# Eight-core GRU and mixture-of-experts kernel: the opening transfers cut and reordered, work of the opening moved between engines and ahead, some waits taken out

## Chip, cores and metric

One Trainium2 chip, all 8 cores, each with 4 of the 32 batch rows. The metric is the device time in microseconds of the slowest core; lower is better.

## The reference

Input `x` is 32 x 128 x 128 (batch, time, channel), `cond` is the initial state, 32 x 128.

```python
def step(H, xs):                       # a GRU, scanned over the 128 time steps
    Z = sigmoid(xz + H @ Whz.T + bhz)  # xz = x @ Wxz.T + bxz, likewise xr, xh
    R = sigmoid(xr + H @ Whr.T + bhr)
    H_tilda = tanh(xh + (R * H) @ Whh.T + bhh)
    H_new = Z * H + (1.0 - Z) * H_tilda
    return H_new, H_new @ Whq.T + bhq
x = x + GRU(x, h0=cond)
# mixture of experts on every token: 8 experts, 2 chosen, one shared
s = sigmoid(x @ router_w.T + cond @ router_t_w.T); top 2 of s + router_bias
x = x + (shared(x) + sum of gate_e * expert_e(x)) / 3
```

## The kernel before

**Layout.** The 128 channels lie on the partitions, the tokens of a core (4 rows of 128 time steps) on the free axis. Two rows make a chunk of 256 columns.

**The recurrence by sweeps.** The GRU isn't stepped through time. A sweep takes the states of the last sweep at all 128 steps, computes gates and candidates from them with whole matmuls, and then solves the linear recurrence `H = Z*H_prev + (1-Z)*cand` by one scan along time on VectorE. There are 15 sweeps over 4 rows; one row of one sweep is an *item*, 60 in all, item 0 to 59. Items 0 to 3 use the inputs alone. The states of items up to 27 are kept in 16 bits and their matmuls run in 16 bits ("round" items); from item 32 the candidates and from item 36 the gates are computed from fp32 states and weights ("full" items), which takes two passes of TensorE for each matmul. A check at the end asks whether the states have settled; a fallback that is not taken here follows.

**One item on the engines.** TensorE: the R gate (`gate_of_item(R)`, which waits for the row's state of the last sweep), the Z gate, and the candidate of the item before (`cand_of_item(item - 1)`, which waits for the reset product). Between them `seed` puts inputs and biases of the coming sweep into the PSUM bank of a chunk. ScalarE: the candidate of `item - 2` (L646), the R gate (L640), the Z gate (L643). VectorE: `weigh_of(item - 2)` (L766, `update = (z - 1) * cand`), `reset_of_item(item)` (L762, `reset = r * state`), `scan_of(item - 2)` (L770). Each engine has its instructions in one fixed order and they meet by semaphores. One wait rides on an instruction; a second wait ahead of it is an instruction of its own in the engine's queue.

**Side work laid between the items by tables of item numbers.** `exact_cand_input(c)` (L385, fp32 input projection of a chunk, `EXACT_CAND`), `keep_high(c)` on ScalarE (L661, its result with the bias as a rounded fp32, `KEEP_HIGH`), `subtract_high(c)` on TensorE and `keep_low(c)` on ScalarE (L666, the rest), then `exact_gate_input` (L398, `EXACT_GATE`) and `keep_gate` (L671, `KEEP_GATE`): the fp32 input projections that the full items need.

**The opening.** SP's queue loads x of chunk 0, x of chunk 1 and `w_rec`, waits for `w_rec` and then loads the weights of the experts. ScalarE's queue loads `w_in` (the three 128 x 128 input weights and two sets of biases, 195.0 KB) and `small` (initial states, a bias, router biases and indices). Meanwhile TensorE runs 72 small matmuls (`keep_warm`). VectorE rounds x to 16 bits and adds the biases (L753), ScalarE rounds the Z and H parts of `w_in` (L626), GpSimd the R part (L993), then builds three bias diagonals (L996), and only then rounds `w_rec` (L998 to L1000). TensorE: inputs of Z, H and R of chunk 0, 6 small matmuls, inputs of Z, H and R of chunk 1, biases of R, and then the items.

**The turn to the experts.** After item 59, `read_out_row(1)`, 10 small matmuls (`WARM_TURN`), `router(turn, 0)` (L503, for rows 0 and 1), then the hidden layers (L492) and the rest of the mixture of experts.

Of the kernel before, what the change touches and what calls it, by code (L numbers as in the profile page):

```python
# [20 lines left out]
ALU = mybir.AluOpType  # L21
# [29 lines left out]
GATE_PIECES = [(gate, b) for gate in (R, Z) for b in range(B)]  # L51
EXACT_CAND = {4: 0, 6: 1}
KEEP_HIGH = {6: 0, 8: 1}
SUBTRACT_HIGH = {8: 0, 9: 1}
KEEP_LOW = {9: 0, 11: 1}
EXACT_GATE = dict(zip((10, 11, 12, 14, 18, 20, 22, 26), GATE_PIECES))
KEEP_GATE = dict(zip((17, 19, 21, 25, 29, 31, 32, 33), GATE_PIECES))


WARM_UP, WARM_WAIT, WARM_TURN = 72, 6, 10  # L60
WARM_COLS = 64
# [13 lines left out]

S_COND = 0
S_BHQ = S_COND + B
S_RBIAS = S_BHQ + 1
# [5 lines left out]
W_BIAS_REC = W_BIAS_IN + GATES  # L84
W_IN_END = W_BIAS_REC + GATES


def gru_moe_program(nc: bass.Bass, x_t, w_in, w_rec, w_moe, small, selectors, out_t):
    with ExitStack() as ctx:
# [93 lines left out]

        small_loaded, w_in_loaded, w_rec_loaded, moe_loaded = sem("small_loaded"), sem("w_in_loaded"), sem("w_rec_loaded"), sem("moe_loaded")
        x_loaded = [sem(f"x_loaded{c}") for c in range(CHUNKS)]
# [111 lines left out]
        @block.sync  # L297
        def _(sp):
            sp.dma_start(tokens(x_sb, 0), tokens(x_t, 0)).then_inc(x_loaded[0], 16)
            sp.dma_start(tokens(x_sb, 1), tokens(x_t, 1)).then_inc(x_loaded[1], 16)  # L300
            sp.dma_start(w_rec_sb[:, :], w_rec).then_inc(w_rec_loaded, 16)
            sp.wait_ge(w_rec_loaded, 16)
            sp.dma_start(moe_w[:, :], w_moe).then_inc(moe_loaded, 16)
            sp.dma_start(sel_sb[:, :, :], selectors).then_inc(moe_loaded, 16)

            def store(turn):
                for b, count in ((0, CB), (B - 2, 1), (B - 1, 1)):
                    sp.wait_ge(final_done, turn * B + b + count)
# [12 lines left out]
        @block.tensor  # L321
        def _(pe):
# [44 lines left out]
            add_input(H, 0).then_inc(first_done, 1)  # L367
            pe.wait_ge(w_in_r_rounded, 1)
            add_input(R, 0)
            keep_warm(banks[6], WARM_WAIT)  # L370
            pe.wait_ge(x_rounded, 2)
            add_input(Z, 1).then_inc(first_done, 1)
            add_input(H, 1).then_inc(first_done, 1)
            add_input(R, 1)

# [31 lines left out]
            def seed_cand(item, full):  # L407

                if item + B >= ITEMS or next_full(item) != full:
                    return  # L410
                pe.wait_ge(cand_done, item + 1)
                if full:
                    pe.wait_ge(cand_low, chunk_of(item) + 1)
                    seed_exact_cand(chunk_of(item))
                else:
                    seed(H, chunk_of(item))
# [81 lines left out]

            def router(turn, c):
                for n in range(CB):  # L500
# [4 lines left out]
                mm.then_inc(scores_done, 1)  # L505

# [57 lines left out]
            def experts(turn):  # L564
# [49 lines left out]
        def _(act):  # L614
            act.dma_start(w_in_sb[:, :], w_in).then_inc(w_in_loaded, 16)
            act.dma_start(small_sb[:, :], small).then_inc(small_loaded, 16)

# [59 lines left out]
            for c in range(CHUNKS):  # L677
                first_z(c, c * CB, CB)
                first_cand(c, c * CB, CB)
            for item in range(B, ITEMS + 2):  # L680
                if item > B + 1:
# [4 lines left out]
                if item < ITEMS:  # L686
                    if not keeps_reset(item):
                        act.wait_ge(r_pre, r_swept(item))
                        r_gate(item % B, r_of(item)).then_inc(r_done, 1)
                    if item in KEEP_HIGH:  # L690
                        keep_high(KEEP_HIGH[item])
                    if item in KEEP_LOW:
# [50 lines left out]
        def _(dve):  # L743
# [3 lines left out]
            def round_x(c):  # L747
# [4 lines left out]
            dve.wait_ge(w_in_loaded, 16)  # L752
            dve.tensor_tensor(bias_sum[:, :], w_in_sb[:, W_BIAS_IN:W_BIAS_REC], w_in_sb[:, W_BIAS_REC:W_IN_END],  # L753
                              ALU.add).then_inc(bias_ready, 1)
            round_x(1)
            dve.wait_ge(small_loaded, 16)

            cond = small_sb[:, S_COND:S_COND + B].rearrange("p (b t) -> p b t", t=1)
            dve.tensor_scalar(update[:, :, 0:1], cond, -1.0, None, ALU.mult)

# [17 lines left out]
            def residual_row(b):  # L778

                dve.wait_ge(y_done, b + 1)  # L780
                dve.scalar_tensor_tensor(out=row_tokens(x1, b), in0=row_out[b], scalar=small_sb[:, S_BHQ:S_BHQ + 1],
# [201 lines left out]
        def _(pool):  # L983
# [7 lines left out]

            pool.wait_ge(w_in_loaded, 16)
# [8 lines left out]

            pool.wait_ge(small_loaded, 16)
            pool.wait_ge(moe_loaded, 32)
            cond = small_sb[:, S_COND:S_COND + B].rearrange("p (b e) -> p b e", e=1)
            of_router = moe_w[:, W_ROUTER_T:W_ROUTER_T + E].rearrange("p (b e) -> p b e", b=1)
# [65 lines left out]
```

## Time and profile before

| what | value |
|---|---|
| three runs | 74.01 us median (73.05 to 74.18) |
| the profiled execution | 73.14 us |
| its span, slowest core (core 7) | 71.3 us |
| spans of the other cores | 70.4 to 70.9 us |
| granted TensorE clock, mean of a core | 0.998 to 1.000 |
| busy shares: TensorE, VectorE, ScalarE, GpSimd | 93%, 80%, 74%, 13% |
| bytes moved | 2.10 MB |

The span is the time from the first to the last instruction of the slowest core; the 1.8 us beside it lie outside. Busy shares are means over stages of different kinds, so each stage has to be read by itself. Times in rows are us from the start of the span of the core that is named.

### The profile page before, as it was taken

Reading aid. Unit: us, or ns where it says so; the run is one execution under the profiler, and the core shown is the slowest. Engines: PE = TensorE matmul, PEld = TensorE weight load, DVE = VectorE, ACT = ScalarE, POOL = GpSimd, SP = SyncE. Lnnn points to the kernel's source line nnn. Section 1 sums busy time; section 2 is a strip of 40 time slices with the busy share of each in tenths; the row PEclk is TensorE's granted clock in tenths of the full one; section 3 lists DMA queues with packets and bytes.
Section 4 is the critical chain, followed back from the end, with each engine's and each line's share of the span. In section 5 each row is a group of like instructions: output and inputs, shape, how many; then the busy total and the mean of one; then the engine's idle time right before and its main releaser. Section 6 shows DMA issues by size and latency. Waiting matters only on the chain.

```text
span 71.3 us, 1887 instructions; the slowest of 8 cores (70.4 to 71.3 us)
## 1 busy us (share of the span) xinstructions
PE 66.5 (93%) x566; PEld 56.6 (79%) x566; DVE 56.9 (80%) x238; ACT 52.9 (74%) x221; POOL 9.5 (13%) x20
## 2 busy tenths in 40 slices
PE   5979899999999989999999999999999999999960
PEld 5966467777786756899999999999978888668950
DVE  0023989999999999999999999999992699987630
ACT  0726799999999999999999999999833595260000
POOL 6329501000000000000000000000007970000000
PEclk9999999999999999999999999999999999999999
DMA  0673950000000000000000000000000000000031
GB/s 0 146 243 61 308 208 2 0 9 0 0 0 9 0 0 0 0 0 0 5 9 0 0 5 0 0 0 0 9 0 0 5 0 0 0 0 0 9 107 40
DMA packets 1342, 2.10 MB, mean 29 GB/s; under 512 B 284, under 2 KB 1204, under 8 KB 1332
## 3 DMA queue, kind: packets, MB, share of 16 engines
q1 hardware_dynamic: 1044, 1.74, 7.9%
q10 hardware_dynamic: 288, 0.24, 1.0%
q8 instruction: 5, 0.08, 0.4%
q14 instruction: 5, 0.04, 0.2%
HBM read 1.71 MB, written 0.26 MB: 28 GB/s over the span
## 4 chain that ended last, share of the span: by engine, by line
PE 59%; DVE 20%; issue 6%; DMA 6%; ACT 5%; DVEq 1%; ACTq 0%
PE bank L324 36%; PE bank L492 10%; DVE state_round L770 7%; DVE update L766 7%; DMA w_in_sb<-w_in 6%; DVE reset_round L762 6%; PE bank L554 5%; PE bank L547 3%; PE bank L531 1%; PE bank L503 1%; ACT cand L646 1%; ACT z_gate L643 1%; ACT r_round L640 1%; PE bank L385 1%; ACT cand L634 1%
## 5 line engine op out<-in xcount | busy, mean ns | idle before, releaser
L766 DVE SCALAR_TENSOR_TENSOR update<-z_gate,cand 128x128 f32<-128x128 f32 x60 | 16.6, 280 | 1.8 <-ACT cand L634 1.1
L646 ACT ACTIVATE cand<-bank 128x128 f32<-128x128 f32 x56 | 15.8, 283 | 1.1 <-PE bank L324 0.8
L324 PE MATMUL bank<-state_full,w_rec_sb 128*128 128x128 f32 x96 | 16.0, 289 | 0.0
L643 ACT ACTIVATE z_gate<-bank 128x128 f32<-128x128 f32 x56 | 16.0, 286 | 0.0
L770 DVE TENSOR_TENSOR_SCAN state_round<-z_gate,update 128x129 f16<-128x129 f32 x32 | 13.6, 428 | 0.0
L324 PE MATMUL bank<-state_round,w_rec_round 128*128 128x128 f16 x60 | 12.5, 221 | 0.8 <-DVE state_round L770 0.3
L324 PEld LDWEIGHTS bank<-state_full,w_rec_sb 128*128 128x128 f32 x96 | 12.5, 190 | 0.4
L324 PE MATMUL bank<-x_round,w_in_round 128*128 128x256 f16 x44 | 11.6, 283 | 0.5 <-ACT w_in_round L626 0.5
L324 PE MATMUL bank<-reset_full,w_rec_sb 128*128 128x128 f32 x56 | 11.3, 284 | 0.2
L324 PE MATMUL bank<-ones_round,bias_diagonal 128*128 128x256 f16 x44 | 11.3, 272 | 0.0
L770 DVE TENSOR_TENSOR_SCAN state_full<-z_gate,update 128x129 f32<-128x129 f32 x24 | 10.1, 421 | 0.0
L656 ACT ACTIVATE bank<-in_full 128x256 f32<-128x256 f32 x24 | 9.4, 390 | 0.0
L324 PEld LDWEIGHTS bank<-state_round,w_rec_round 128*128 128x128 f16 x60 | 5.6, 96 | 4.6 <-ACT r_round L640 1.2
L324 PEld LDWEIGHTS bank<-reset_full,w_rec_sb 128*128 128x128 f32 x56 | 8.5, 190 | 0.6 <-ACT cand L646 0.5
L640 ACT ACTIVATE r_full<-bank 128x128 f32<-128x128 f32 x28 | 7.9, 281 | 0.2
L762 DVE TENSOR_TENSOR reset_full<-r_full,state_full 128x128 f32<-128x128 f32 x24 | 7.0, 290 | 1.2
L492 PE MATMUL bank<-x,moe_w 128*128 128x256 f32 x32 | 7.6, 384 | 0.0
L640 ACT ACTIVATE r_round<-bank 128x128 f16<-128x128 f32 x24 | 6.8, 283 | 0.5 <-PE bank L324 0.5
L1009 POOL TENSOR_TENSOR change<-state_end,state_full 128x516 f32<-128x516 f32 x1 | 1.3, 1277 | 42.3 <-DVE state_end L770 42.3
L492 PEld LDWEIGHTS bank<-x,moe_w 128*128 128x128 f32 x32 | 5.9, 190 | 0.7
L324 PE MATMUL bank<-reset_round,w_rec_round 128*128 128x128 f16 x28 | 6.2, 222 | 0.1
L762 DVE TENSOR_TENSOR reset_round<-r_round,state_round 128x128 f16<-128x128 f16 x28 | 6.1, 219 | 0.0
(100 smaller groups left out, 104.6 us busy)
## 6 DMA issues: line engine op xcount, KB each, us to landing
moe_w<-w_moe SPq DMA_DIRECT2D x1, 968.0 KB
x_sb<-x_t SPq DMA_DIRECT2D x2, 128.0 KB, 3.9
w_in_sb<-w_in ACTq DMA_DIRECT2D x1, 195.0 KB, 4.1
w_rec_sb<-w_rec SPq DMA_DIRECT2D x1, 192.0 KB, 4.1
out_t<-out_sb SPq DMA_DIRECT2D x1, 128.0 KB, 1.8
out_t<-out_sb SPq DMA_DIRECT2D x2, 64.0 KB, 1.6
small_sb<-small ACTq DMA_DIRECT2D x1, 34.5 KB, 4.2
sel_sb<-selectors SPq DMA_DIRECT2D x1, 24.0 KB
```

The lines of the kernel that those rows point to most:

```text
L324: return pe.matmul(dst, lhs, rhs, start=start, stop=stop, skip_group_check=True)
L492: return pe.matmul(dst, weights(col), tokens(x1, c), start=True, stop=True)
L547: pe.matmul(dst, weights(W_SW2 + n * C), hid_s[:, c, n, lo:hi], start=(n == 0), stop=False, skip_group_check=True)
L554: mm = pe.matmul(dst, weights(W_RW2 + pair * C), hid_r[:, c, pair, lo:hi], start=False, stop=(pair == PAIRS - 1), skip_group_check=True)
L640: return act.activation(row_tokens(out, b, count), bank_of(R, b, count), ACT.Sigmoid)
L643: return act.activation(z_gate[:, b:b + count, 1:SLOT], by_row(bank_of(Z, b, count)), ACT.Sigmoid)
L646: return act.activation(row_tokens(cand, b, count), bank_of(H, b, count), ACT.Tanh)
L656: act.activation(gate_bank[gate][c], tokens(in_full[:, gate, :], c), ACT.Copy).then_inc(r_seeded if gate == R else z_seeded, 1)
L762: return dve.tensor_tensor(by_row(row_tokens(out, b, count)), by_row(row_tokens(r, b, count)), states[:, b:b + count, 0:T], ALU.mult)
L766: return dve.scalar_tensor_tensor(out=update[:, b:b + count, 1:SLOT], in0=z_gate[:, b:b + count, 1:SLOT], scalar=1.0, in1=by_row(row_token ...
L770: return dve.tensor_tensor_scan(out[:, b, 0:SLOT], z_gate[:, b, :], update[:, b, :], 0.0, ALU.mult, ALU.subtract)
L1009: pool.tensor_tensor(change[:, :], state_end[:, :, :].rearrange("p b t -> p (b t)"), state_full[:, :, :].rearrange("p b t -> p (b t)"), AL ...
```

## The change

1. **Transfers.** `w_in` is split: ScalarE's queue first loads its Z and H parts with the biases and, new, the initial states (266 columns, 133.0 KB), then x of chunk 1. SP's queue loads x of chunk 0, then the R part of `w_in` (64 KB), then `w_rec`; `small` comes behind the wait for `w_rec`, and its first user (`residual_row(0)`) waits for it.
2. **Bias diagonals** are made on VectorE, behind the rounding of x, instead of on GpSimd.
3. **Opening order of TensorE.** The R input of chunk 0 comes behind the Z and H inputs of chunk 1. Both `exact_cand_input` stand between the R biases and the first item, instead of in items 4 and 6.
4. **Side work.** Both `keep_high` stand on ScalarE ahead of item 4. `subtract_high` moves from items 8 and 9 to 4 and 6, `keep_low` from 9 and 11 to 8 and 9; three of the `exact_gate_input` and two of the `keep_gate` change items.
5. **Waits.** `weigh_of` no longer waits for the Z gate, only for the candidate. `reset_of_item` waits for the R gate alone, or for the state alone in the sweep that reuses R gates. `seed_cand` drops a wait from item 32 on.
6. **The turn.** `router` of row 0 goes ahead of the small matmuls, of which 6 stay instead of 10.

```diff
-EXACT_CAND = {4: 0, 6: 1}
-KEEP_HIGH = {6: 0, 8: 1}
-SUBTRACT_HIGH = {8: 0, 9: 1}
-KEEP_LOW = {9: 0, 11: 1}
-EXACT_GATE = dict(zip((10, 11, 12, 14, 18, 20, 22, 26), GATE_PIECES))
-KEEP_GATE = dict(zip((17, 19, 21, 25, 29, 31, 32, 33), GATE_PIECES))
+SUBTRACT_HIGH = {4: 0, 6: 1}
+KEEP_LOW = {8: 0, 9: 1}
+EXACT_GATE = dict(zip((10, 11, 12, 14, 18, 22, 26, 28), GATE_PIECES))
+KEEP_GATE = dict(zip((17, 21, 25, 27, 29, 31, 32, 33), GATE_PIECES))
-WARM_UP, WARM_WAIT, WARM_TURN = 72, 6, 10
+WARM_UP, WARM_WAIT, WARM_TURN = 72, 6, 6
...
             sp.dma_start(tokens(x_sb, 0), tokens(x_t, 0)).then_inc(x_loaded[0], 16)
-            sp.dma_start(tokens(x_sb, 1), tokens(x_t, 1)).then_inc(x_loaded[1], 16)
+            sp.dma_start(w_in_sb[:, 0:Z * P], w_in[:, 0:Z * P]).then_inc(w_in_r_loaded, 16)
             sp.dma_start(w_rec_sb[:, :], w_rec).then_inc(w_rec_loaded, 16)
             sp.wait_ge(w_rec_loaded, 16)
+            sp.dma_start(small_sb[:, :], small).then_inc(small_loaded, 16)
...
             add_input(H, 0).then_inc(first_done, 1)
-            pe.wait_ge(w_in_r_rounded, 1)
-            add_input(R, 0)
             keep_warm(banks[6], WARM_WAIT)
             pe.wait_ge(x_rounded, 2)
             add_input(Z, 1).then_inc(first_done, 1)
             add_input(H, 1).then_inc(first_done, 1)
+            pe.wait_ge(w_in_r_rounded, 1)
+            add_input(R, 0)
             add_input(R, 1)
...
             add_bias(R, 1)
+            for c in range(CHUNKS):
+                exact_cand_input(c)
             pe.wait_ge(diagonal_ready, H + 1)
...
-                if item in EXACT_CAND:
-                    exact_cand_input(EXACT_CAND[item])
...
                     read_out_row(1)
+                    router(turn, 0, (0,))
                     keep_warm(banks[2], WARM_TURN)
-                router(turn, 0)
+                router(turn, 0, range(1 - turn, CB))
...
-            act.dma_start(w_in_sb[:, :], w_in).then_inc(w_in_loaded, 16)
-            act.dma_start(small_sb[:, :], small).then_inc(small_loaded, 16)
+            act.dma_start(w_in_sb[:, Z * P:], w_in[:, Z * P:]).then_inc(w_in_loaded, 16)
+            act.dma_start(tokens(x_sb, 1), tokens(x_t, 1)).then_inc(x_loaded[1], 16)
...
+            for c in range(CHUNKS):
+                keep_high(c)
             for item in range(B, ITEMS + 2):
...
+            cond = w_in_sb[:, W_COND:W_IN_END].rearrange("p (b t) -> p b t", t=1)
+            dve.tensor_scalar(update[:, :, 0:1], cond, -1.0, None, ALU.mult)
             round_x(1)
-            dve.wait_ge(small_loaded, 16)
...
+            dve.wait_ge(ident_made, 1)
+            dve.wait_ge(bias_ready, 1)
+            for gate in range(GATES):
+                dve.tensor_scalar(bias_diagonal[:, gate * P:(gate + 1) * P], ident_bf[:, :], bias_sum[:, gate:gate + 1], None, ALU.mult).then_inc(diagonal_ready, 1)
...
             def weigh_of(item):
-                dve.wait_ge(z_done, item + 1)
                 dve.wait_ge(cand_done, item + 1)
...
             def reset_of_item(item):
-                dve.wait_ge(r_done, r_swept(item))
-                dve.wait_ge(state_done, item - B + 1)
+                if keeps_reset(item):
+                    dve.wait_ge(state_done, item - B + 1)
+                else:
+                    dve.wait_ge(r_done, r_swept(item))
...
-            pool.wait_ge(bias_ready, 1)
-            for gate in range(GATES):
-                pool.tensor_scalar(bias_diagonal[:, gate * P:(gate + 1) * P], ident_bf[:, :], bias_sum[:, gate:gate + 1], None, ALU.mult).then_inc(diagonal_ready, 1)
             pool.wait_ge(w_rec_loaded, 16)
```

## Rows read from the trace of the kernel before

**Rows 1.** Span and granted clock of cores, two of eight.

```profile
core 0: 70.8 us, clock 1.000
core 7: 71.3 us, clock 1.000
```

**Rows 2.** Chain that ended last, core 7: start, us, what.

```profile
23.70 0.02 DVEq L933
...
29.40 21.86 PE bank L324 x174
```

**Rows 3.** Transfer of w_in, core 7: KB, us to landing.

```profile
w_in_sb<-w_in ACTq DMA_DIRECT2D x1, 195.0 KB, 4.1
```

**Rows 4.** Timeline of the opening, core 7: start us, us, engine, line.

```profile
4.92 0.51 ACT L626 ACTIVATE w_in_round<-w_in_sb 128x128 f16<-128x128 f32 x2 [1.71 <-DMA w_in_sb<-w_in]
...
5.38 0.80 PE L324 MATMUL bank<-x_round,w_in_round 128*128 128x256 f16 x3 [0.53 <-ACT w_in_round L626]
...
6.54 0.50 PE L324 MATMUL bank<-x_round,w_in_round 128*128 128x256 f16 x3
...
6.88 0.67 PE L324 MATMUL bank<-ones_round,bias_diagonal 128*128 128x256 f16 x4
...
7.96 0.65 PE L385 MATMUL bank<-x_sb,w_in_sb 128*128 128x256 f32 x2
...
8.08 0.28 ACT L640 ACTIVATE r_round<-bank 128x128 f16<-128x128 f32 x1 [0.31 <-PE bank L324]
...
8.71 0.28 ACT L640 ACTIVATE r_round<-bank 128x128 f16<-128x128 f32 x1 [0.18 <-PE bank L324]
...
9.02 0.23 DVE L762 TENSOR_TENSOR reset_round<-r_round,state_round 128x128 f16<-128x128 f16 x1
...
9.53 0.47 ACT L661 ACTIVATE in_high<-bank,bias_sum 128x256 fp32r<-128x256 f32 x1
...
9.88 0.28 ACT L643 ACTIVATE z_gate<-bank 128x128 f32<-128x128 f32 x1
```

**Rows 5.** Timeline of core 0, opening and update of item 7.

```profile
3.95 0.51 ACT L626 ACTIVATE w_in_round<-w_in_sb 128x128 f16<-128x128 f32 x2 [0.73 <-DMA w_in_sb<-w_in]
...
4.78 0.82 PE L324 MATMUL bank<-x_round,w_in_round 128*128 128x256 f16 x3
...
7.59 0.28 ACT L640 ACTIVATE r_round<-bank 128x128 f16<-128x128 f32 x1 [0.28 <-PE bank L324]
...
11.35 0.27 DVE L766 SCALAR_TENSOR_TENSOR update<-z_gate,cand 128x128 f32<-128x128 f32 x1
```

**Rows 6.** VectorE's updates on core 7: items 5, 7, 28.

```profile
10.55 0.29 DVE L766 SCALAR_TENSOR_TENSOR update<-z_gate,cand 128x128 f32<-128x128 f32 x1 [0.31 <-ACT cand L646]
...
11.94 0.26 DVE L766 SCALAR_TENSOR_TENSOR update<-z_gate,cand 128x128 f32<-128x128 f32 x1
...
26.56 0.29 DVE L766 SCALAR_TENSOR_TENSOR update<-z_gate,cand 128x128 f32<-128x128 f32 x1
```

**Rows 7.** ScalarE and VectorE about a late candidate, item 24, core 7.

```profile
22.96 0.36 ACT L671 ACTIVATE in_full<-bank,bias_sum 128x128 f32<-128x128 f32 x1
...
23.37 0.29 ACT L646 ACTIVATE cand<-bank 128x128 f32<-128x128 f32 x1
...
23.27 0.42 DVE L770 TENSOR_TENSOR_SCAN state_round<-z_gate,update 128x129 f16<-128x129 f32 x1
23.76 0.29 DVE L766 SCALAR_TENSOR_TENSOR update<-z_gate,cand 128x128 f32<-128x128 f32 x1
```

**Rows 8.** A late reset among the full items, core 7.

```profile
41.01 0.27 ACT L640 ACTIVATE r_full<-bank 128x128 f32<-128x128 f32 x1
...
41.31 0.29 DVE L762 TENSOR_TENSOR reset_full<-r_full,state_full 128x128 f32<-128x128 f32 x1
```

**Rows 9.** The turn to the experts, core 7.

```profile
52.92 0.33 DVE L781 SCALAR_TENSOR_TENSOR x<-bank,small_sb,x_sb 128x128 f32<-128x128 f32 x1
53.14 0.61 PE L503 MATMUL bank<-moe_w,x 128*128 128x8 f32 x4
```

More of the change, by code:

```diff
@@ L73 @@
 W_END = W_ROUTER_T + E
-S_COND = 0
-S_BHQ = S_COND + B
+S_BHQ = 0
 S_RBIAS = S_BHQ + 1
@@ L84 @@
 W_BIAS_REC = W_BIAS_IN + GATES
-W_IN_END = W_BIAS_REC + GATES
+W_COND = W_BIAS_REC + GATES
+W_IN_END = W_COND + B
 def gru_moe_program(nc: bass.Bass, x_t, w_in, w_rec, w_moe, small, selectors, out_t):
@@ L182, in gru_moe_program @@
         all_rows = [banks[gate * CHUNKS] for gate in range(GATES)]
-        small_loaded, w_in_loaded, w_rec_loaded, moe_loaded = sem("small_loaded"), sem("w_in_loaded"), sem("w_rec_loaded"), sem("moe_loaded")
+        small_loaded, w_in_loaded, w_in_r_loaded, w_rec_loaded, moe_loaded = sem("small_loaded"), sem("w_in_loaded"), sem("w_in_r_loaded"), sem("w_rec_loaded"), sem("moe_loaded")
         x_loaded = [sem(f"x_loaded{c}") for c in range(CHUNKS)]
@@ L412, in seed_cand @@
                 if full:
-                    pe.wait_ge(cand_low, chunk_of(item) + 1)
+                    if item < FULL_ITEM:
+                        pe.wait_ge(cand_low, chunk_of(item) + 1)
                     seed_exact_cand(chunk_of(item))
@@ L497, in read_out, with router @@
                 add(by_row(out_ps[c]), weights(W_Q), rows(state_end, c, 1, SLOT), stop=True).then_inc(y_done, CB)
-            def router(turn, c):
-                for n in range(CB):
+            def router(turn, c, only=range(CB)):
+                for n in only:
                     b = c * CB + n
@@ L504, in router @@
                                    skip_group_check=True)
-                mm.then_inc(scores_done, 1)
+                if CB - 1 in only:
+                    mm.then_inc(scores_done, 1)
             def shared_hidden(turn, c, n):
@@ L689, in _ @@
                         r_gate(item % B, r_of(item)).then_inc(r_done, 1)
-                    if item in KEEP_HIGH:
-                        keep_high(KEEP_HIGH[item])
                     if item in KEEP_LOW:
@@ L752, in _ @@
             dve.wait_ge(w_in_loaded, 16)
-            dve.tensor_tensor(bias_sum[:, :], w_in_sb[:, W_BIAS_IN:W_BIAS_REC], w_in_sb[:, W_BIAS_REC:W_IN_END],
+            dve.tensor_tensor(bias_sum[:, :], w_in_sb[:, W_BIAS_IN:W_BIAS_REC], w_in_sb[:, W_BIAS_REC:W_COND],
                               ALU.add).then_inc(bias_ready, 1)
+            cond = w_in_sb[:, W_COND:W_IN_END].rearrange("p (b t) -> p b t", t=1)
+            dve.tensor_scalar(update[:, :, 0:1], cond, -1.0, None, ALU.mult)
             round_x(1)
-            dve.wait_ge(small_loaded, 16)
-            cond = small_sb[:, S_COND:S_COND + B].rearrange("p (b t) -> p b t", t=1)
-            dve.tensor_scalar(update[:, :, 0:1], cond, -1.0, None, ALU.mult)
+            dve.wait_ge(ident_made, 1)
+            dve.wait_ge(bias_ready, 1)
+            for gate in range(GATES):
+                dve.tensor_scalar(bias_diagonal[:, gate * P:(gate + 1) * P], ident_bf[:, :], bias_sum[:, gate:gate + 1], None, ALU.mult).then_inc(diagonal_ready, 1)
             def reset_state(b, states, r, out, count=1):
@@ L778, in residual_row @@
             def residual_row(b):
+                if b == 0:
+                    dve.wait_ge(small_loaded, 16)
                 dve.wait_ge(y_done, b + 1)
@@ L990, in _ @@
             pool.tensor_scalar(ident_minus[:, :], ident_bf[:, :], -1.0, None, ALU.mult).then_inc(ident_rounded, 1)
-            pool.wait_ge(w_in_loaded, 16)
+            pool.wait_ge(w_in_r_loaded, 16)
             pool.tensor_copy(w_in_round[:, 0:Z * P], w_in_sb[:, 0:Z * P]).then_inc(w_in_r_rounded, 1)
-            pool.wait_ge(bias_ready, 1)
-            for gate in range(GATES):
-                pool.tensor_scalar(bias_diagonal[:, gate * P:(gate + 1) * P], ident_bf[:, :], bias_sum[:, gate:gate + 1], None, ALU.mult).then_inc(diagonal_ready, 1)
             pool.wait_ge(w_rec_loaded, 16)
@@ L1000, in _ @@
             pool.tensor_copy(w_rec_round[:, H * P:], w_rec_sb[:, H * P:]).then_inc(w_rec_h_rounded, 1)
-            pool.wait_ge(small_loaded, 16)
+            pool.wait_ge(w_in_loaded, 16)
             pool.wait_ge(moe_loaded, 32)
-            cond = small_sb[:, S_COND:S_COND + B].rearrange("p (b e) -> p b e", e=1)
+            cond = w_in_sb[:, W_COND:W_IN_END].rearrange("p (b e) -> p b e", e=1)
             of_router = moe_w[:, W_ROUTER_T:W_ROUTER_T + E].rearrange("p (b e) -> p b e", b=1)
@@ L1040 @@
     shared = {
-        "w_in": side_by_side(arr(L0_cond_Wxr).T, arr(L0_cond_Wxz).T, arr(L0_cond_Wxh).T,
-                             np.stack([arr(L0_cond_bxr), arr(L0_cond_bxz), arr(L0_cond_bxh)], axis=1),
-                             np.stack([arr(L0_cond_bhr), arr(L0_cond_bhz), arr(L0_cond_bhh)], axis=1)),
         "w_rec": side_by_side(arr(L0_cond_Whr).T, arr(L0_cond_Whz).T, arr(L0_cond_Whh).T),
@@ L1055, in inputs_of @@
             "x_t": np.ascontiguousarray(arr(x)[own].transpose(2, 0, 1).reshape(C, N)),
+            "w_in": side_by_side(arr(L0_cond_Wxr).T, arr(L0_cond_Wxz).T, arr(L0_cond_Wxh).T,
+                                 np.stack([arr(L0_cond_bxr), arr(L0_cond_bxz), arr(L0_cond_bxh)], axis=1),
+                                 np.stack([arr(L0_cond_bhr), arr(L0_cond_bhz), arr(L0_cond_bhh)], axis=1),
+                                 arr(cond_1024)[own].T),
             **shared,
-            "small": side_by_side(arr(cond_1024)[own].T, arr(L0_cond_bhq)[:, None],
+            "small": side_by_side(arr(L0_cond_bhq)[:, None],
                                   np.tile(arr(L1_cond_router_bias), (P, B)), iota),
```

## Prediction

> **What bounds the kernel now.** I read the spans of the cores first. They differ by 0.9 us and core 7 is the slowest, so what sets core 7 apart counts as much as what all cores share [rows 1]. Then the chain that ended last, for the stages: from 29.40 us on core 7 TensorE works without a hole for 21.86 us, through the full items [rows 2], and after the turn to the experts again. Before that, the round items (to about 27.4 us) are VectorE's: its update, reset and scan follow each other every 0.655 us, a pace found between most neighbouring updates. So the time is: opening, then 24 round items at VectorE's pace, then work that TensorE alone sets. A shift won ahead of 27.4 us is carried to the end; one inside TensorE's part has to shorten TensorE's own queue.
>
> The opening is not the same on all cores. On core 7 ScalarE starts to round `w_in` at 4.92 and the first input matmul starts at 5.38 [rows 4]: it waits for the transfer, which took 4.1 us [rows 3]. On core 0 the rounding starts at 3.95, and the first input matmul still starts only at 4.78, when the 72 small matmuls are through [rows 5]. So an earlier landing is worth nothing on core 0, and at most 5.38 - 4.78 = 0.60 us on core 7.
>
> **1. Transfers.** Ahead of the matmuls stand 128.0 + 195.0 KB before, and 128.0 + 133.0 KB after. Of the 4.1 us [rows 3] at least 1 us passes before bytes move, so the saving is at most a fifth of some 3 us. I take 0.2 us for core 7, between 0 (the landing is a fixed delay) and the 0.60 above; for core 0 it is 0. The Trainium skill (DMA: Bandwidth & Descriptors, "Anatomy of one DMA") has a fixed cost of some 2 us that is mostly the receipt of the last byte, and 436 GB/s beside it; by it 62 KB less would be worth an estimated 0.14 us. Chunk 1 of x now shares its time with the R part and `w_rec`; it has to be rounded by about 5.7 us on core 0. See rival C. `small` is used first at 52.33 us and is loaded long before that.
>
> **2. Diagonals on VectorE.** No row shows this instruction there. Between 0.16 us (its sum of biases) and 0.6 us each (GpSimd's time), three take 0.5 to 1.8 us; I take 0.2 each, near its other short instructions. VectorE has nothing to do between the rounding of x (done at 5.55 on core 7) and its first update at 6.83, a hole of 1.3 us less the 0.26 us of the initial states, which move forward. So it costs 0, and at the upper end it would push the updates by up to 0.6 us. GpSimd gets free earlier, which nobody waits for.
>
> **3. The opening order.** I follow the queue to the first R gate on ScalarE.
> - Chunk 1's first input came 6.54 - 5.38 = 1.16 us behind chunk 0's first [rows 4]; without the R input between them, 0.97.
> - Then four inputs and two biases at 0.11 each (6.54 to 6.88 for three [rows 4]): 0.66.
> - Two exact projections, each of two passes. A pass at full pace is 0.22; the first of a pair took 0.27, and the pair 0.65 to the last result [rows 4]. So both hold TensorE for 0.27 + 3 x 0.22 = 0.92.
> - ScalarE's second `keep_high` starts 0.42 behind the start of the last half, that is 0.2 behind the projections' end, and holds ScalarE for 9.88 - 9.53 = 0.36 [rows 4]. Then the R gate of item 4.
>
> Core 7: 5.18 + 0.97 + 0.66 + 0.92 + 0.20 + 0.36 = 8.29, against 8.08 [rows 4]: 0.21 later, in spite of the earlier landing. Core 0: 4.78 + 0.97 + 0.66 + 0.92 + 0.20 + 0.36 = 7.89, and as inputs there are up to 0.21 apart until about 6.4 us, some 0.36 more: 8.25, against 7.59 [rows 5]: 0.66 later.
>
> What comes back: from there to the update of item 7 before took 11.94 - 8.08 = 3.86 us on core 7. The step that stands out is item 5, whose candidate waited behind the second exact projection on TensorE and a `keep_high` on ScalarE [rows 4, 6]. With both gone I add: R gate of item 5 +0.63 (8.71 - 8.08), its reset +0.31 (9.02 - 8.71), scan and update of item 4 +0.13 and +0.34; item 5's update +0.69, limited by `subtract_high` of 0.2 us that now stands on TensorE before its candidate; items 6 and 7 +0.655 each. That is 3.41 us. Item 7's update comes at 11.70 on core 7, against 11.94: **0.24 us earlier**. On core 0 it comes at 11.66 against 11.35 [rows 5]: **0.31 us later**. The side work taken out of items 8 to 11 had cover, since VectorE was the bound there.
>
> **4. Waits on VectorE.** From the update of item 7 to that of item 28 are 26.56 - 11.94 = 14.62 us [rows 6]. 21 items at 0.655 are 13.75, so 0.87 us are lost, at seven updates whose candidate was late. Item 24 shows one: a `keep_gate` of ScalarE at 22.96 pushes the Z gate and with it the candidate; that ends at 23.37 + 0.29 = 23.66, and the update starts at 23.76 [rows 7], 0.10 us later. Between them stands the separate wait, at 23.70 [rows 2]. A wait that rides on its instruction is shorter: the R gate of item 5 ends at 8.99 and its reset starts at 9.02 [rows 4], 0.03 us. So the embedded wait gives back 0.07 at each late update, and the second separate wait, for the state, another 0.025 at the reset behind it (0.21 instead of 0.18 after the update). That is 0.095 each where it was alone. Moving the `keep_gate` of item 19 away frees two late updates wholly (2 x 0.045), the one of item 27 that comes in makes a new one (0.08). I count the six that stay: 0.04 once and 0.08 five times, 0.44 in all against 0.87: **0.43 us less**, bounds 0 and 0.87. At updates whose candidate is early the separate wait passes while VectorE is busy, and nothing is won.
>
> Among the full items the same wait is there at half the updates, but the reset behind it waits for the R gate: it ends at 41.01 + 0.27 = 41.28 and the reset starts at 41.31 [rows 8]. ScalarE, kept by the refill of a bank, sets that. TensorE has no hole. I take 0; if the wait did set TensorE's pace, see rival D.
>
> The Trainium skill speaks against this part (VectorE: DVE Perf Modes, "The DRAIN you can't avoid" and "Rules for kernel authors"): chained instructions took the same time with a semaphore behind each as with one behind the last, so one should cut instructions and not semaphores. Those were semaphores that an instruction raises; the one here is an instruction of the queue with somebody late behind it. By the rule the term would be 0, which is rival B.
>
> **5. The turn.** Row 0's router matmuls (0.22 us) move into the time in which TensorE ran small matmuls, four of which go (4 x 0.03). Row 1's need VectorE's product of 52.92 + 0.33 = 53.25, so they can start at 53.29, against 53.36 now, 0.22 behind 53.14 [rows 9]: **0.08 us less**, between 0 and 0.2. Leaving small matmuls out makes no new hole, so I expect the granted clock to stay at 1.000 [rows 1].
>
> **Sum.** Core 7: -0.24 - 0.43 - 0.08 = -0.75, span 70.6. Core 0: +0.31 - 0.43 - 0.08 = -0.20, span 70.6 as well; the other cores lie between. So the slowest core gains 0.7 us: 73.14 becomes 72.4 us for the profiled execution. That one lies 0.87 us under the median of the three runs. On the scale of the median, 74.01 - 0.7 = **73.3 us**; with the bounds of the terms (-0.3 to -1.1) 72.9 to 73.7.
>
> **Rivals**, on the median's scale.
> - **B, the waits are free.** The late updates move only because ScalarE is late, and VectorE's loop makes it up anyway. For: most waits pass while VectorE is busy. Against: the 0.10 against 0.03 us. Then core 0 is the slowest with +0.31 - 0.08: span 71.0, 73.7 us. Chance 0.18.
> - **C, slower: chunk 1 of x lands late.** It was second on SP's queue; now it is second on ScalarE's, while R part and `w_rec` run beside it. `w_rec` landed at 5.8 us on core 7 and 6.3 on core 0. If x lands with it, its rounding ends at 6.6, Z of chunk 1 starts at 6.66 instead of 5.77 on core 0, and the rest follows one for one: span 70.6 + 0.9 = 71.5, 74.2 us. It decides from the point at which the rounding ends later than 5.7 us. Against: it lands 0.35 us behind `w_in` today with about the same bytes ahead. Chance 0.12.
> - **D, the full items speed up too.** Two items take 1.75 us there; TensorE's twelve passes of 0.11 and the seeds (0.25) are 1.6. If 0.07 us of each pair goes with the separate wait, 14 pairs give 1.0 us more: 72.3 us. Against: the late R gate above. Chance 0.12.
>
> **Chances.** Forecast 0.55, B 0.18, C 0.12, D 0.12, others 0.03. About 2% is what a measurement of this kernel can tell from no change, 1.5 us here. Only D reaches it, and the tail of the forecast where the slowest run before was slow by a late landing that the new order mends: 0.20 faster. Slower by 2% needs more than C gives, 0.05. The rest, 0.75, is within. The range goes a little past D and C, from 72.1 to 74.3.
>
> **What would show it.** First input matmul of the slowest core nearer to 4.78; first R gate later than before on cores like core 0 by some 0.6 us, and item 7's update by some 0.3; no separate wait ahead of updates, and 0.03 us from a late candidate to its update; items 7 to 28 in 14.2 us instead of 14.62; full items as long as before. I'm wrong if items 7 to 28 keep their 14.6 us, if the small diagonals or x hold chunk 1 up, or if the full items get shorter.

## The result, and the profile after

| what | before | after |
|---|---|---|
| ten runs each, median | 73.27 us (72.78 to 74.18) | 73.93 us (73.58 to 76.11) |
| ratio after / before | | 1.012, 95% interval 1.007 to 1.018 |
| the profiled execution | 73.14 us | 74.05 us |
| its span, slowest core | 71.3 us (core 7) | 72.2 us (core 2) |

The changed kernel is slower by 1.2%, where the forecast had it faster by 1%. The time itself, 73.93 us, lies in the range given, but only because the three runs that the forecast started from had a median 0.7 us above that of all ten. The direction was wrong. (Ratios are of executions in the faster of two states that such programs have; the profiled execution of e2 fell into the slower one, and it is read from item 59 on alone.)

The spans of three cores after [rows 1]:

```profile
core 2: 72.2 us, clock 0.988
...
core 4: 70.1 us, clock 1.000
...
core 7: 72.1 us, clock 0.993
```

Core 7 lost 0.8 us and core 4 won 0.7. A change in the compute that all cores share would not do that. So the next question is where on the way to the end the time went. First, the opening and the updates of core 7 after, start and duration in us; they answer to [rows 4, 6, 7].

```profile
4.04 0.51 ACT L629 ACTIVATE w_in_round<-w_in_sb 128x128 f16<-128x128 f32 x2 [0.82 <-DMA w_in_sb<-w_in]
...
4.70 0.57 DVE L764 TENSOR_SCALAR bias_diagonal<-ident_bf,bias_sum 128x128 f16<-128x128 bf16 x3
4.78 0.61 PE L324 MATMUL bank<-x_round,w_in_round 128*128 128x256 f16 x2
...
8.07 0.27 ACT L643 ACTIVATE r_round<-bank 128x128 f16<-128x128 f32 x1
...
11.44 0.27 DVE L771 SCALAR_TENSOR_TENSOR update<-z_gate,cand 128x128 f32<-128x128 f32 x1
...
22.68 0.29 ACT L649 ACTIVATE cand<-bank 128x128 f32<-128x128 f32 x1
...
23.00 0.29 DVE L771 SCALAR_TENSOR_TENSOR update<-z_gate,cand 128x128 f32<-128x128 f32 x1
...
25.80 0.29 DVE L771 SCALAR_TENSOR_TENSOR update<-z_gate,cand 128x128 f32<-128x128 f32 x1
```

Item 7's update comes at 11.44 (before 11.94). The candidate of item 24 ends at 22.68 + 0.29 = 22.97 and its update starts at 23.00: 0.03 us behind, as forecast, where it was 0.10 [rows 7]. Item 28's update comes at 25.80, 14.36 us after item 7's (before 14.62). Up to here everything on this core got faster (on core 0 item 7's update is 0.04 us later, 11.39 against 11.35). The long unbroken work of TensorE in the full items (chain of waits, core 7) is shorter too, 21.72 us where [rows 2] have 21.86:

```profile
28.72 21.72 PE bank L324 x174
```

Now the end of core 7. Before: VectorE's last output, and SP's issues of the three stores of the output, first start and total duration.

```profile
67.74 1.91 SPq L309 DMA_DIRECT2D out_t<-out_sb  x3
...
69.00 0.29 DVE L886 SCALAR_TENSOR_TENSOR out_sb<-bank,x 128x128 f32<-128x128 f32 x1 [0.60 <-PE bank L554]
```

After:

```profile
66.89 2.99 SPq L309 DMA_DIRECT2D out_t<-out_sb  x3
...
68.16 0.29 DVE L893 SCALAR_TENSOR_TENSOR out_sb<-bank,x 128x128 f32<-128x128 f32 x1 [0.60 <-PE bank L556]
```

The last output starts **0.84 us earlier** (forecast for this core: 0.75). But behind it come 71.3 - 69.00 = 2.3 us before and 72.1 - 68.16 = 3.9 us after. The three issues take 2.99 us in place of 1.91, and the 1.08 more is all in the third (1.41 us, before 0.33). What else ran then is seen in the DMA queues, window by window. Before, core 7, 66.0 to 68.3 us (GB/s in 40 slices; then packets, MB and share of the queue):

```profile
GB/s 0 0 0 0 0 0 0 0 0 0 0 0 0 0 0 0 0 0 0 285 0 0 0 0 0 0 0 0 0 0 0 0 0 0 0 0 0 0 0 0
...
q8 instruction: 1, 0.02, 3.0%
```

After, core 7, 67.8 to 69.6 us:

```profile
q8 instruction: 1, 0.02, 5.8%
```

Queue q8 brings instructions, 16 KB in one packet on one DMA engine. Before, it began in slice 20, at 67.12 us, was through in 1.1 us, and the first store's bytes moved only after it. After the change it began at 67.83, in the middle of the stores, took 1.67 us, and the third store's issue ended 0.38 us behind it. What stands beside the late end is a transfer that no line of the code asks for. On core 0 the issue isn't drawn out (its transfer began at 68.27, 0.1 us ahead of the third issue), and SP's final wait for the stores is longer instead, 1.3 us where it was 0.3:

```profile
SPq L319 <- DMA out_t<-out_sb: 1.3, 1, 1.3
```

All eight cores, by stages in us (median; in brackets the latest core). The tail runs from the start of the last output on VectorE to the end of the span; the last column is the number of TensorE's instructions that start ahead of its last branch, counted in the trace.

| kernel | first R gate | items 7 to 28 | 34 to 59 | last output | tail | end | TensorE's count |
|---|---|---|---|---|---|---|---|
| before | 7.60 | 14.62 | 21.88 | 68.38 (69.00) | 2.37 | 70.75 (71.33) | 1211 |
| after | 8.02 | 14.34 | 21.74 | 68.03 (68.32) | **3.92** | 71.58 (72.23) | 1191 |

TensorE runs 20 instructions fewer: 12 waits of `seed_cand` and 4 small matmuls of 2 instructions each. My theory from here on: the 16 KB transfer starts when TensorE has about 1200 instructions behind it (1194 to 1206 executed when it began, in the profiles with 1205 and more). With 1211 that point lies ahead of the stores; with 1191 it isn't reached ahead of the branch that TensorE takes at the end, so the transfer starts only behind it (1.0 to 1.7 us behind, on the eight cores), among the stores. The Trainium skill has the background (Runtime: NRT & Kernel Launch, "Instruction fetch mechanics"): instructions come in 16 KiB blocks by the engine's own DMA queue, "mostly hidden", and a taken branch whose target isn't there forces a fetch. For TensorE the size agrees with the trace (VectorE's instructions come in 8 KB each); the hiding doesn't hold here. That the branch is what sets the transfer off is argued from the order in time.

### The profile page after: what moved, and what is told of

It is laid out like the page before. It is cut to its first block, busy times and chain, and to the rows that moved or that the text cites. A ratio compares the mean times of both kernels' runs of the same rounds, so it can differ in the third digit from the quotient of the medians.

```text
span 72.2 us, 1754 instructions; the slowest of 8 cores (70.1 to 72.2 us)
## 1 busy us (share of the span) xinstructions
PE 66.0 (91%) x562; PEld 56.9 (79%) x562; DVE 56.2 (78%) x241; ACT 52.8 (73%) x221; POOL 7.4 (10%) x17
## 4 chain that ended last, share of the span: by engine, by line
PE 60%; DVE 25%; DMA 5%; ACT 3%; issue 1%
PE bank L324 36%; DVE state_round L775 12%; PE bank L493 10%; DVE update L771 7%; DMA w_in_sb<-w_in 5%; PE bank L556 5%; DVE reset_round L767 5%; PE bank L549 3%; PE bank L504 1%; PE bank L533 1%; ACT in_high L664 1%; PE bank L357 1%; ACT r_round L643 1%; PE bank L385 1%; PE bank L525 0%
## 5 line engine op out<-in xcount | busy, mean ns | idle before, releaser
L357 PE MATMUL bank<-const-bfloat16-1.0 128*64 128x64 bf16 x84 | 4.8, 235 | 0.8 <-PEq L1071 0.8
## 6 DMA issues: line engine op xcount, KB each, us to landing
w_in_sb<-w_in ACTq DMA_DIRECT2D x1, 133.0 KB, 3.8
```

What stands on the lines that cost most here:

```text
L357: pe.matmul(bank[0:WARM_COLS, 0:WARM_COLS], one, one, start=True, stop=True)
```

## Experiments

Ratios are to the kernel before on the same chip, with their 95% interval. Where the expectations name theories, each says what it stands for.

**e1: TensorE's count up from 1191 to 1201**, by twenty satisfied waits in items 12 to 31.

```diff
+                if 12 <= item < 32:
+                    for _ in range(1):
+                        pe.wait_ge(ones_filled, 1)
```

> The changed kernel with 20 waits more on TensorE, long satisfied, one in each of items 12 to 31. Its instructions up to the branch are then as many as in the kernel before. Theory F (the last 16 KB transfer of instructions, which began at 66.4 to 67.1 us before and at 67.1 to 68.6 us after the change, collides with the stores): that transfer starts ahead of the first store again, the time from the last output instruction on VectorE to the end falls from 2.7 to 4.2 us back to 2.4 us on every core, and the kernel gains 1.0 to 1.5 us on the changed one, some 0.3 us faster than before (ratio 0.99 to 1.00). Rival G (the tail is longer because of something else in the changed kernel, its shorter VectorE stream or the extra transfer on SP's queue): the tail stays at 3.3 to 4.2 us and the ratio at 1.01.

Ratio 1.020 (1.017 to 1.023). The twenty waits became only ten instructions. The transfer still began at 67.2 to 68.6 us, and the tail was 3.12 us in the median and 4.28 on the worst core. So 1201 isn't enough, and the theory was neither shown nor refuted. The median tail is shorter than the changed kernel's 3.92 us all the same, with VectorE's queue as it is there.

**e2: the kernel before, its count cut by 20** to 1191, by leaving out its ten small matmuls at the turn and nothing else.

```diff
-WARM_UP, WARM_WAIT, WARM_TURN = 72, 6, 10
+WARM_UP, WARM_WAIT, WARM_TURN = 72, 6, 0
```

> The kernel before with none of the 10 small matmuls at the turn to the experts, that is 20 instructions of TensorE less, as in the changed kernel, and nothing else. Theory F: the last transfer of instructions moves behind the first store, the tail grows from 2.4 us to 3.3 to 4.2 us, and the kernel gets 0.8 to 1.8 us slower than before (ratio 1.01 to 1.025), though its last output instruction comes no later. Rival G: tail 2.4 us and ratio 1.00.

Ratio 1.013 (1.010 to 1.016): **the old kernel becomes slower by 1.3% when it does less.** Nothing else of the change is in it. The matmuls left out don't slow the compute: from item 59's update to the last output it is 15.78 us, before 15.84. Its tail is 3.08 us (2.98 to 3.50) against 2.37. The stores on core 7 look as in the changed kernel:

```profile
66.98 2.88 SPq L309 DMA_DIRECT2D out_t<-out_sb  x3
```

**e3: the waits of VectorE back** (part 5), all else as changed.

```diff
             def weigh_of(item):
+                dve.wait_ge(z_done, item + 1)
...
-                if keeps_reset(item):
-                    dve.wait_ge(state_done, item - B + 1)
-                else:
-                    dve.wait_ge(r_done, r_swept(item))
+                dve.wait_ge(r_done, r_swept(item))
+                dve.wait_ge(state_done, item - B + 1)
```

> The changed kernel with the waits of VectorE for the Z gate and for both R gate and state put back, some 113 instructions on VectorE. Prediction's step 4: from the update of item 7 to that of item 28 takes 14.35 us on core 0 in the changed kernel; with the waits back 14.6 to 14.7 (rival B: no more than 14.4, the rest of the gain being the moved side work). Theory F: the tail is as long as in the changed kernel. Rival G with VectorE's stream as its cause: tail back at 2.4 us.

Ratio 1.019 (1.015 to 1.023): without part 5 the kernel looks slower still, though this interval overlaps that of the change (1.007 to 1.018). Items 7 to 28 take 14.93 us against 14.34: here the waits cost 0.59 us. The tail is 3.07 us instead of 3.92. VectorE's queue is 116 instructions shorter without the waits, and one of its own 8 KB instruction transfers then begins at 69.5 to 70.4 us (in e3 only at 71.7 or later, when the kernel is over). Where the third store is late already, it runs beside that store's bytes.

**e4: the exact projections and their roundings back** in their old items.

```diff
-            for c in range(CHUNKS):
-                exact_cand_input(c)
...
+                if item in EXACT_CAND:
+                    exact_cand_input(EXACT_CAND[item])
```

> The changed kernel with the exact projections and keep_high, subtract_high and keep_low in their old places. The prediction's step 3: the first R gate of ScalarE comes at 7.3 to 7.6 us on core 0 in place of 8.02, and the update of item 7 at 11.1 to 11.3 in place of 11.39, so the last output instruction comes 0.1 to 0.3 us earlier. If instead the early projections pay, it comes later than 11.39. The tail does not change by this.

Ratio 1.012 (1.009 to 1.014), as with the change whole; tail 3.76 us.

**e5: the count up to 1219**, by 56 satisfied waits (28 instructions) in items 5 to 11.

```diff
+                if 5 <= item < 12:
+                    for _ in range(8):
+                        pe.wait_ge(ones_filled, 1)
```

> The changed kernel with 56 satisfied waits more on TensorE, eight in each of items 5 to 11, where TensorE has the most slack (in the run with 20 waits the build made only 10 instructions of them, and TensorE reached its branch with 1201 instead of 1211 instructions behind it). Here some 28 to 50 instructions come in, so that TensorE has more than 1211 behind it at the branch. Theory F: the last 16 KB of instructions then start before 67 us, ahead of the first store, the tail from the last output instruction to the end falls from 3.9 us (median of the cores) to 2.4 to 2.6, and the kernel takes 72.4 to 73.0 us, ratio 0.99 to 1.00. If VectorE's late transfer of 8 KB at 70.1 us lengthens the tail by itself, it stays at 3.1 us or more. Rival G: 3.9 us.

Ratio 1.002 (0.9995 to 1.005). The transfer began at 65.2 to 66.2 us on all cores, the tail is back at 2.36 us (2.32 to 2.42), and TensorE's work got later: the last output is at 68.68. Against the changed kernel, item 7's update comes 0.3 us later and items 7 to 28 take 0.3 us more, which fits a ratio that doesn't fall under 1. The stores of core 7 take their 1.91 us again:

```profile
67.50 1.91 SPq L309 DMA_DIRECT2D out_t<-out_sb  x3
```

**e6, e8: e5 with the projections back, and e5 with the transfers back** as they were before the change. The edit of e6 is that of e4; of e8:

```diff
-            sp.dma_start(w_in_sb[:, 0:Z * P], w_in[:, 0:Z * P]).then_inc(w_in_r_loaded, 16)
+            sp.dma_start(tokens(x_sb, 1), tokens(x_t, 1)).then_inc(x_loaded[1], 16)
...
-            act.dma_start(w_in_sb[:, Z * P:], w_in[:, Z * P:]).then_inc(w_in_loaded, 16)
-            act.dma_start(tokens(x_sb, 1), tokens(x_t, 1)).then_inc(x_loaded[1], 16)
+            act.dma_start(w_in_sb[:, :], w_in).then_inc(w_in_loaded, 16)
+            act.dma_start(small_sb[:, :], small).then_inc(small_loaded, 16)
```

> The same with the exact projections and keep_high in their old places. The last output instruction comes 0.2 to 0.35 us earlier than in the run with the padding alone, since item 7's update came at 11.05 instead of 11.39 on a core whose inputs started at 4.78; tail as there. If theory F holds this is the fastest kernel, ratio 0.985 to 0.995.

> The padded changed kernel with the transfers in their old order (w_in whole and then small on ScalarE's queue, both parts of x and w_rec on SP's), the initial states still in w_in. The prediction's step 1: an earlier landing is worth 0 on cores that wait for the small matmuls and up to 0.6 us on a late one. So the first input matmul starts at 4.78 on most cores and later on some (5.0 to 5.5), the median last output instruction comes as in the padded kernel, the latest one 0 to 0.3 us later; ratio equal to the padded kernel's or up to 0.004 above.

Ratios 1.001 (0.9985 to 1.004) and 1.003 (0.9998 to 1.006): neither can be told from e5. The latest first input matmul was at 5.26 us in e8 and 5.04 in e5.

**e7: the waits of VectorE alone**, in the kernel before.

```diff
             def weigh_of(item):
-                dve.wait_ge(z_done, item + 1)
...
-                dve.wait_ge(r_done, r_swept(item))
-                dve.wait_ge(state_done, item - B + 1)
+                if keeps_reset(item):
+                    dve.wait_ge(state_done, item - B + 1)
+                else:
+                    dve.wait_ge(r_done, r_swept(item))
```

> The kernel before with the waits of VectorE taken out as in the changed one and nothing else. Items 7 to 28 take 14.0 to 14.3 us instead of 14.62, the opening and the full items as before. TensorE's instructions are untouched, so by theory F its last transfer stays ahead of the stores and the tail at 2.4 us: 0.4 to 0.6 us faster than before, ratio 0.992 to 0.995. VectorE's last 8 KB move from 56 us to the end; if that alone lengthens the tail, it is over 2.6 us and the gain is gone. Rival B (waits are free): 14.6 us, ratio 1.00.

Ratio 0.999 (0.996 to 1.002), tail 2.38 us. Items 7 to 28: 14.34 against 14.62, so the term is there. Items 34 to 59: 21.74 against 21.88. But from item 59's update to the last output it took 16.19 us instead of 15.84, which ate 0.35 of it. In the kernel before, the last residual on VectorE starts 0.70 us behind the start of TensorE's read-out that it needs, 0.11 us behind its end as the trace models it (core 3):

```profile
53.92 0.59 PE L324 MATMUL bank<-state_end,moe_w 128*128 128x256 f32 x2
...
54.62 0.48 DVE L775 SCALAR_TENSOR_TENSOR x<-bank,small_sb,x_sb 128x256 f32<-128x256 f32 x1 [1.35 <-PE bank L324]
```

In e7 it starts 1.07 us behind the start and 0.48 behind the end:

```profile
53.51 0.59 PE L324 MATMUL bank<-state_end,moe_w 128*128 128x256 f32 x2
...
54.58 0.48 DVE L775 SCALAR_TENSOR_TENSOR x<-bank,small_sb,x_sb 128x256 f32<-128x256 f32 x1 [1.71 <-PE bank L324]
```

TensorE had given its result, VectorE's separate wait for it was through at 54.17, and VectorE had nothing else to do. What held it isn't seen and stays open.

**e9: the count up to 1211 again, at no cost.** Ten small matmuls where TensorE waits with nothing to do: five behind item 4, five behind the read-out of row 0.

```diff
+            def keep_busy(bank, count):
+                one = nc.const_aps.tensor(1.0, (P, WARM_COLS), BF16)
+                for _ in range(count):
+                    pe.matmul(bank[0:WARM_COLS, 320:320 + WARM_COLS], one, one, start=True, stop=True, skip_group_check=True)
...
             for item in range(B, ITEMS + 1):
+                if item in (5,):
+                    keep_busy(banks[6], 5)
...
                     read_out_row(0)
+                    keep_busy(banks[7], 5)
```

> The changed kernel with 10 small matmuls (20 instructions) more in TensorE's stream, so that it is as long as before the change, put where TensorE waits with nothing to do: 5 behind item 4, 5 behind the read-out of row 0. Theory F (the end is lost to the 16 KB of instructions that TensorE fetches after its branch instead of ahead of it): the fetch begins at 66 to 67 us, ahead of the stores, the tail behind the last output instruction is 2.4 us instead of 3.9, the last output instruction stays at 68.0 (median of the cores) and 68.3 (latest), so the span is 70.7 and the ratio 0.990 to 0.995. Rival G (the tail hangs on the kernel being earlier or on VectorE's shorter stream, not on TensorE's instruction count): tail 3 us or more, ratio 1.01. Rival H (the small matmuls hold something up, as the padding waits did with 0.3 us): tail 2.4, last output instruction 68.5, ratio 1.00.

In e9 to e11 the last five small matmuls, which have the start flag set, take out the router's condition that stands in the same bank. The kernel so leaves it out of the routing of rows 2 and 3, for at least a part of their time steps; the instructions are the same. **Ratio 0.992 (0.989 to 0.995).** The transfer began at 65.3 to 66.3 us, the tail is 2.36 us (2.34 to 2.40), items 7 to 28 take 14.32. The changed kernel with 20 more instructions is 2% faster than without them and 0.8% faster than the kernel before. Core 0:

```profile
66.87 1.91 SPq L309 DMA_DIRECT2D out_t<-out_sb  x3
...
68.13 0.29 DVE L901 SCALAR_TENSOR_TENSOR out_sb<-bank,x 128x128 f32<-128x128 f32 x1 [0.60 <-PE bank L564]
```

**e10: e9 with the projections back** (the edit of e4; the first five small matmuls stand ahead of item 4, where TensorE then waits). **e11: e9 with 7 small matmuls in place of 10** (count 1205).

```diff
-                    keep_busy(banks[6], 5)
+                    keep_busy(banks[6], 2)
```

> The same with the exact candidate projections and their roundings back in their old items, the 5 first small matmuls ahead of item 4. Theory F and the 0.2 to 0.35 us that the projections cost ahead of item 4 in the earlier runs: tail 2.4 us, last output instruction 67.8 (median), span 70.2 to 70.5, ratio 0.985 to 0.990, the fastest version. Rival: the projections' place is made up later, ratio as of the run before it within 0.002.

> The changed kernel with 7 small matmuls (14 instructions, 1205 to the branch). 1201 left the fetch behind the branch and 1211 put it ahead. This one look says on which side of 1205 the point lies: tail 2.4 us with the fetch ahead of the stores, or 3 to 4 us with it among them. I expect it among them on most cores, since in the kernel before the fetch starts when about 1200 of the 1211 instructions are through and the branch then has to come late enough.

e10: ratio 0.989 (0.986 to 0.991), tail 2.37. Its interval overlaps e9's, so I can't say that it is the faster of the two. e11 has one execution: tail 2.39 us, transfers at 65.5 to 66.6 us. I had expected them among the stores, which was wrong: 1205 is enough. With 1201 it isn't, and the point lies between.

**e12: e10 with the condition left whole** (the last five small matmuls without the start flag).

```diff
-                    keep_busy(banks[7], 5)
+                    keep_busy(banks[7], 5, start=False)
```

> The kernel of the run before the last but one (10 small matmuls, exact candidate projections in their old items) with one thing mended: the last five small matmuls, in the bank that already holds the router's condition, no longer set the start flag, which had wiped that condition out. So all of the computation is done, with the same instructions. Theory F: ratio 0.986 to 0.991, tail 2.4 us, last output instruction 67.8. Rival: the missing condition had changed the work and so the time; then the ratio would leave that interval.

**Ratio 0.990 (0.985 to 0.994)**, 72.36 us, tail 2.34 us. This version does all of the computation and beats both kernels. It isn't the changed kernel plus small matmuls alone, as its projections stand in their old items; that one wasn't run with the condition whole. Its slowest core is core 1, whose transfer of `w_in` landed late; the stores are those of the kernel before:

```profile
67.21 1.91 SPq L311 DMA_DIRECT2D out_t<-out_sb  x3
...
68.47 0.29 DVE L903 SCALAR_TENSOR_TENSOR out_sb<-bank,x 128x128 f32<-128x128 f32 x1 [0.60 <-PE bank L566]
```

## Why the prediction was wrong

**The step that failed** is the one that stands behind the sum: a shift won ahead of 27.4 us "is carried to the end", so that the span falls by what the compute wins. It was carried to the last output (latest core 69.00 to 68.32, median 68.38 to 68.03) and lost behind it: the tail went from 2.37 to 3.92 us. That term, +1.55 in the median, wasn't in the sum at all. None of the rivals had it either; rival C, the slower one, was refuted: x of chunk 1 was rounded at 4.88 us on core 0 and at 5.44 on the latest core, and C needed it later than 5.7. Taken out of the changed kernel (e9) the ratio goes from 1.012 to 0.992, and put alone into the old one (e2) it gives 1.013. Of the 1.55, some 0.7 come with TensorE's count alone: e2 has a tail of 3.08 us, and e3 one of 3.07.

The rest, 0.85, is in the changed kernel and not in e3, and it is only in part accounted for. VectorE's late 8 KB transfer has a share. On ten cores of the changed kernel, e1 and e4 it began 0.2 to 0.7 us behind the end of the third store's issue, and that store's last byte then came 0.96 to 1.55 us behind the issue. Where it began more than 0.75 us behind, or far from the store as in e2 and on six cores of e3, and TensorE's transfer was through too, it was 0.85 to 0.89 us. That is worth up to 0.7 us, some 0.35 on core 7. The other share is the third issue: 1.25 to 1.6 us on five of the changed kernel's cores, about 1 us on most of e1, e2 and e3. It follows TensorE's own transfer, which took 1.4 to 1.8 us there and mostly 1.0 to 1.4 in the others. As e1 has VectorE's queue of the changed kernel and a median tail of 3.12, the 0.85 can't be put down to the waits as a whole; why TensorE's transfer took longer stays open. No run moved the 8 KB alone, and in e5, e7 and e9 VectorE's transfer at the end costs nothing.

Could it have been seen? The queue line of the old kernel's page has these instruction transfers, and the last one, at 67.12 us on core 7, stood 0.6 us ahead of the first store's issue. I counted what the removed instructions cost, and not where the stream of instructions would then be refilled.

**Step by step:**

- **1, transfers.** Over the ten kernels profiled with the new order and the four with the old one, ScalarE starts to round `w_in` at 4.04 against 4.33 us (medians of 80 and 32 cores): 0.29 us earlier, where I took 0.2. Since the small matmuls cover it on most cores, the first input matmul comes 0.12 earlier on average (4.77, 4.89). Late cores remain, up to 5.74. On core 7 it gave the full 5.38 - 4.78 = 0.60, three times what I took, and part of that is this execution's luck: x of chunk 0, whose transfer isn't changed, landed at 3.82 there and not at 4.69. The Trainium skill (DMA: Bandwidth & Descriptors, "Anatomy of one DMA"), which the prediction cites here, has its 2 us from transfers issued by GpSimd; these are issued on SP and ScalarE, and that of `w_in` took 4.1 us [rows 3].
- **2, diagonals.** 0.57 us for three, 0.2 each, and nothing waits behind them. Right.
- **3, opening order.** First R gate at 8.03 us on core 0 and 8.07 on core 7; forecast 8.25 and 8.29, before 7.59 and 8.08. Item 7's update at 11.39 and 11.44; forecast 11.66 and 11.70. The 3.41 us between them was measured as 3.36. I was 0.2 late with the R gate, and on core 7 the nearness is luck: its inputs started at 4.78 where I had 5.18, but chunk 1's inputs ran up to 0.21 us apart where I had 0.11. The cores differ: on cores 1 and 6 after, the first inputs ran 0.11 apart and not 0.21, and the R gate came at 7.5. From the first input matmul to item 7's update it is 6.17 us with the projections ahead of item 4 (32 cores of four kernels) and 6.33 with them in their old items (24 cores of three), each with a spread of 0.6 and more. With e1's eight cores among the former it is 6.20. So their move gains 0.13 to 0.16 in the median, and nothing that the ratios can tell (e4 and the change, e5 and e6, e9 and e10). What I expected in e10, that it costs 0.2 to 0.35, came from comparing two cores and was wrong.
- **4, waits.** Items 7 to 28 took 0.28 us less (bounds 0 to 0.87, taken 0.43), the same in e7, so it is the waits that do it. With the side work at its new places they are worth 0.59 (e3). The mechanism, 0.03 in place of 0.10 us behind a late candidate, was right. Rival B (nothing) is refuted. The rule of the Trainium skill (VectorE: DVE Perf Modes, "Rules for kernel authors") that semaphores aren't worth cutting doesn't carry over to a wait that is an instruction of its own behind a late producer.
- **Full items.** 0.14 us less; forecast 0, rival D had 1.0. It is there in e7, where VectorE's waits alone are out (21.74), and in e3, where they are back and `seed_cand`'s are out (21.73), so either part of the waits gives it, and both together no more. That they didn't stay as long as before was one of the signs of being wrong.
- **5, the turn.** From item 59's update to the last output 15.82 against 15.84 us: 0.02 less, forecast 0.08. On core 7 the row-1 router starts at 52.52, 0.10 us behind its input, when the six small matmuls are through; I had 0.04.
- **Granted clock.** It stayed at 1.00 up to the last matmul. The lower means of the cores after (0.987 to 0.999) come from the longer idle end: 0.75 from 70 to 71 us on core 2, and 0.50, the lower level of 1.2 GHz, behind it, when TensorE had nothing left.

## What to carry to other kernels

An edit also moves the points at which an engine's instructions are refilled, and near the end of a short kernel a refill can land among the output stores: look at the instruction queues (their lines in the list of DMA queues, and windows of it) beside the stores before and after each edit. When the compute got shorter and the kernel didn't, compare the last compute instruction with the end of the span first. Twenty instructions that do nothing, put where the engine is idle, were worth 2% here.

## What the runs showed of the hardware

- TensorE's last 16 KB instruction transfer took 0.9 to 1.5 us ahead of the stores and up to 1.8 us among them. A store issued on SP while it ran took up to 1.6 us to issue instead of 0.33, ending up to 0.39 us behind the transfer (changed kernel, e1 to e4). One issued just as the transfer began was issued in 0.33, and its last bytes moved about 1 us later than usual (1.76 us behind the issue and not 0.85, core 0 of the changed kernel, counted from the end of the issue).
- Satisfied waits in a row aren't free on TensorE: with 28 of them in items 5 to 11 (e5), the way from the first input matmul to item 7's update is 6.85 us where it is 6.17 without, and items 7 to 28 take 14.66 and not 14.35. Ten small matmuls in true holes cost nothing that can be measured (e9: 6.10 and 14.32).
- Small matmuls with the start flag, writing other columns of a bank, took out what had been accumulated in that bank before; without the flag it stayed (e10 against e12).
- After an early start of the first inputs, neighbouring input matmuls ran 0.21 us apart on some cores and 0.11 on others of the same execution, at a granted clock of 1.00 on both. It moves the first R gate by 0.5 us, more than most terms of the sum. Its cause wasn't tried.
